# Slot comparison and input moments moved to step 1, input statistics to step 15, in a pipelined attention and expert kernel

### What is the reference?

```python
x = x + xattn(layernorm(x), ctx, q_w, q_b, kv_w, kv_b, proj_w, proj_b)
x = x + ffn(layernorm(x), gate_w, gate_b, w1, b1, w2, b2)
# ffn, over all 8192 tokens:
top_l, top_i = top_k(xf @ gate_w + gate_b, 3)
gates = softmax(top_l)
oh  = one_hot(top_i.reshape(-1), E)
pos = (cumsum(oh, axis=0) * oh).sum(-1) - 1         # slot of a token in its expert
buf = zeros(E, C, D).at[fe, pos].set(xf[tok], mode='drop')
h = gelu(einsum('ecd,edh->ech', buf, w1) + b1)
y = einsum('ech,ehd->ecd', h, w2) + b2              # added to the tokens, times their gates
```

### What was edited?

On VectorE, `input_stats` is cut in two: the statistics (`bn_stats`) stay and go from step 14 to step 15; the moments (`bn_aggr`) become `input_moments`, and go to step 1 of the next iteration. The comparison that makes `hot_slot` goes from step 13 to step 1 of the next iteration, where its batch is `b5`. Both stand ahead of `normalise(v, b3, 0)`.

```diff
                     for t in range(NT):
                         v.bn_stats(stats1[:, t, :], xb[b.parity][:, t, :]).then_inc(stats1_s, 1)
+
+                def input_moments(b):
+
                     wait(dve, ln1_s, b.n * 3)
                     wait(dve, stats1_s, b.n * NT + NT)
                     settle(dve)
...
                             v.max(top[:, t, :], logit[:, t, :]).then_inc(top_s, 1)
+                    if s == 1 and b5.valid:
+
+                        wait(dve, pos_s, (b5.n + 1) * (NT * TOPK))
+                        wait(dve, tab_p, b5.n)
+                        v.tensor_tensor(hot_slot[:], pos[:].unsqueeze(3).to_broadcast([P, NT, TOPK, CAP]),
+                                        iota[:].unsqueeze(1).unsqueeze(1).to_broadcast([P, NT, TOPK, CAP]),
+                                        ALU.is_equal).then_inc(slot_s, 1)
+                    if s == 1 and nxt.valid and not starts(b1_):
+                        input_moments(nxt)
                     if s == 1 and b3.valid:
                         normalise(v, b3, 0)
...
                     if s == 7 and nxt.valid and starts(nxt):
                         input_stats(nxt)
-                    if s == 14 and nx2.valid and not starts(nx2):
+                        input_moments(nxt)
+                    if s == 15 and nx2.valid and not starts(nx2):
                         input_stats(nx2)
+                        if starts(b0):
+                            input_moments(nx2)
...
-                    if s == 13 and b4.valid:
-
-                        wait(dve, pos_s, (b4.n + 1) * (NT * TOPK))
-                        wait(dve, tab_p, b4.n)
-                        v.tensor_tensor(hot_slot[:], pos[:].unsqueeze(3).to_broadcast([P, NT, TOPK, CAP]),
-                                        iota[:].unsqueeze(1).unsqueeze(1).to_broadcast([P, NT, TOPK, CAP]),
-                                        ALU.is_equal).then_inc(slot_s, 1)
```

More of the change, by code:

```diff
@@ L924, in iteration @@
                 nxt = batch(pair, odd, -1)
-                b0, b1_, b2_, b3, b4 = (batch(pair, odd, lag) for lag in range(5))
+                b0, b1_, b2_, b3, b4, b5 = (batch(pair, odd, lag) for lag in range(6))
                 if part == "front":
-                    nxt, b1_, b2_, b3, b4 = (NONE,) * 5
+                    nxt, b1_, b2_, b3, b4, b5 = (NONE,) * 6
                 nx2 = NONE if part == "front" else batch(pair, odd, -2)
```

### What did one profiled run look like?

The page is one execution under the profiler, slowest core; times in us unless marked ns, Lnnn a source line. Parts: engine busy times, 40 slices in busy tenths (PEclk is TensorE's granted clock), DMA queues, the critical chain, the costliest instruction groups (busy, mean ns, idle before and its releaser), DMA issues. The chain is left out here.

```text
span 1281.3 us, 34888 instructions
## 1 busy us (share of the span) xinstructions
PE 1227.3 (96%) x10458; PEld 1025.0 (80%) x10458; DVE 766.0 (60%) x2413; ACT 662.7 (52%) x1573; POOL 682.8 (53%) x1039
## 2 busy tenths in 40 slices
PE   7799999999999999999999998999999999999997
PEld 6567777777777777777777666999999999999996
DVE  3668998989989898998989886112112111121111
ACT  4267666767776766777676661323323323323322
POOL 5246676677766767776776535333333433334322
PEclk9899999999999999999999999999999999999999
DMA  8346566566666656666664547999999999999992
GB/s 192 100 113 184 149 167 181 148 176 160 170 171 170 180 147 173 161 168 173 166 179 132 160 130 234 268 313 322 319 329 334 337 326 327 324 323 329 319 296 53
DMA packets 402903, 275.58 MB, mean 215 GB/s; under 512 B 25953, under 2 KB 388193, under 8 KB 402849
## 3 DMA queue, kind: packets, MB, share of 16 engines
q1 hardware_dynamic: 390560, 256.01, 70.4%
q0 software_dynamic: 12288, 18.88, 6.5%
HBM read 221.88 MB, written 52.43 MB: 214 GB/s over the span
## 5 line engine op out<-in xcount | busy, mean ns | idle before, releaser
L978 DVE TENSOR_REDUCE mx<-sm_ps 128x2 f32<-128x512 f32 x512 | 340.2, 681 | 30.6 <-PE sm_ps L503 29.8
L837 ACT ACTIVATE prob<-st_ps 128x512 f32<-128x512 f32 x512 | 291.7, 596 | 67.3 <-PE st_ps L513 65.0
L1379 POOL DMA_INDIRECT out<-prob,idx x64 | 101.9, 1592 | 250.8 <-DVE prob L1180 223.3
L503 PE MATMUL sm_ps<-k_stack,q_stack 96*128 96x256 bf16 x1024 | 199.4, 276 | 23.5 <-DVE mx L978 12.5
L513 PE MATMUL st_ps<-q_stack,k_stack 98*128 98x256 bf16 x1024 | 196.1, 273 | 1.8 <-DVE mx L978 0.6
L904 ACT ACTIVATE prob<-st_ps,b1c 128x128 f32<-128x128 f32 x256 | 73.0, 368 | 159.3 <-PE st_ps L745 159.3
L904 ACT ACTIVATE prob<-sm_ps,b1c 128x128 f32<-128x128 f32 x256 | 72.8, 368 | 157.6 <-PE sm_ps L745 157.5
L526 PE MATMUL av_ps<-prob,v_ones 128*32 128x256 f32 x2048 | 138.8, 389 | 0.0
L503 PEld LDWEIGHTS sm_ps<-k_stack,q_stack 96*128 96x128 bf16 x1024 | 82.6, 98 | 68.2 <-DVE mx L978 38.3
L1164 DVE TENSOR_SCALAR pick<-picks 128x128 fp32r (+1 forms) x64 | 14.5, 227 | 195.4 <-PE av_ps L759 97.7
L745 PEld LDWEIGHTS sm_ps<-prob,w1r 128*128 128x128 f32 x1024 | 119.3, 192 | 2.4 <-DVE prob L1162 0.8
(11 more groups left out here) (195 smaller groups left out, 2247.9 us busy)
## 6 DMA issues: line engine op xcount, KB each, us to landing
w1r<-in_L_ffn_w SPq DMA_DIRECT2D x64, 1024.0 KB, 6.8
w2r<-in_L_ffn_w SPq DMA_DIRECT2D x128, 512.0 KB, 5.3
q_dram<-q_parts SPq DMA_DIRECT2D x32, 384.0 KB, 2.8
k_dram<-k_parts SPq DMA_DIRECT2D x32, 384.0 KB, 3.2
q_stack<-q_dram SPq DMA_DIRECT2D x64, 192.0 KB, 3.4
k_stack<-k_dram SPq DMA_DIRECT2D x64, 192.0 KB, 3.2
rows_dram<-rows SPq DMA_DIRECT2D x32, 320.0 KB, 2.5
xb<-in_x SPq DMA_DIRECT2D x32, 256.0 KB, 3.6
```

Source lines behind the costliest of these rows:

```text
L503: last = mm(sm_ps[h % 2][:, t], q_stack[p][0:ROWS, h, t * P:(t + 1) * P], k_stack[p][0:ROWS, h, :], start=True, stop=True)
L837: nc.scalar.activation(prob[quad % 2][:, s % 4], st_ps[s % 2][:], ACT.Exp, scale=float(HD) ** -0.5).then_inc(prob_s, 1)
L978: v.tensor_reduce(mx[b1_.parity][:, :, s], sm_ps[s % 2][:], AX.X, ALU.max).then_inc(mx_s, 1)
L1379: g.indirect_dma_start(out_rows[:, :], bass.IndirectOffsetOnAxis(ap=idx[r][:], axis=0), y[r % YS], None, compute_op=ALU.add).then_inc(y_ou ...
```

### How long did it take before?

| | |
|---|---|
| median of 3 runs | 1279.08 us (1279.02 to 1280.92) |
| the profiled execution | 1283.64 us, span 1281.3 us |
| busy share of the span: PE, PEld | 96%, 80% |
| DVE, ACT, POOL | 60%, 52%, 53% |
| granted TensorE clock, mean | 0.991 |
| 120 to 720 us (steady pipeline): PE, DVE, POOL busy | 581.2, 543.0, 417.3 of 600 us |
| 790 to 1281 us (experts): PE, DVE busy | 480.9, 95.3 of 491 us |

### What happened to the run time?

Run time stayed within half a per cent, up by 0.29%.

| | before | after |
|---|---|---|
| median of 6 runs | 1279.17 us (1278.76 to 1281.25) | 1284.36 us (1283.28 to 1286.09) |
| ratio to before | | 1.0029, 95% interval 1.0016 to 1.0041 |
| the profiled execution, and its span | 1283.64, 1281.3 us | 1285.9, 1283.6 us |

The changed kernel is slower by 0.29%, 3.7 us by the ratio (2.0 to 5.2 us).

What follows compares the result with a forecast made beforehand. The steady period was taken as bound by the k_stack loop through VectorE's k remainder, GpSimd's split, store and load. 27 x 0.25 = +6.8 us, all else nothing, gave 1286 us, range 1277 to 1292.

Steps and rivals of the forecast that it cites:

- Fill, drain and expert stage: nothing.: Outside the steady iterations, in fill, drain and expert stage, the change adds no time.
- the slip of 0.25 us an iteration, 27 times: Steady iterations: the k remainder of step 7, then store, load and next step 0 come 0.25 us later; +6.8 us.
- the sum of records: Step 1 on VectorE: comparison and moments total 1.20 us; 0.85 fit idle time, 0.35 don't, overlap leaves about 0.25.
- VectorE had no further slack up to step 7: From step 1's reciprocal to step 7 VectorE has no further idle time, so the k remainder slips by 0.25 us.
- TensorE is not held in steps 13 to 15: Steps 13 to 15, where comparison and moments are taken out: VectorE is behind, but TensorE isn't held.
- in step 0 waits for k_stack alone: Before step 0 of steady iterations: TensorE's one gap, where the scores wait for the reloaded k_stack.
- the rival of the prediction: Steps 13 to 15: VectorE's late maxima secretly held TensorE's scores; net 0.15 us an iteration, 1275 us; chance of faster 0.18.
- The chain from the k remainder over split, store and load to the next step 0: Steady iterations: VectorE delays before step 7's k remainder pass through GpSimd's split, store and load to the scores, lengthening the period.
- Statistics in step 15 cost nothing: Step 15 on VectorE: the moved statistics add nothing, since VectorE waits for TensorE at step 0.
- the comparison beside GpSimd's x_parts subtraction: Comparison runs beside x_parts subtraction instead of hot_tok; counted as nothing, since GpSimd idles a microsecond before each split.

### Why the prediction had the direction and the size, but not the cause

The forecast was 1286 us, 6.8 us slower, in the range 1277 to 1292. Measured were 1284.36 us, ratio 1.0029 (1.0016 to 1.0041). The number fell in the range by luck: the loss was foreseen in the 27 steady iterations, by an argument that the runs refute, and lies in one instruction of the drain, the last iterations, into which no new batch enters.

**The main cause.** In the last iteration but one, the comparison that makes the slots of batch 30 stands on VectorE behind the logits of the next batch, which wait for TensorE's gate matmuls; TensorE needs the comparison right after these. So it stalls for 2.13 us. Behind the stall come, in program order, 28 filler matmuls (on zeros, written in to keep the engine busy) and then the position sums, on which the gathers of the expert stage depend. From the gates to the first expert matmul the kernel took 13.2 us before and 16.3 us after, 3.1 us more. With that one comparison back in step 13 and all else left moved, the ratio to the kernel before was 0.9999 (0.9985 to 1.0013); with that one alone moved it was 1.0019 (1.0006 to 1.0032). With that comparison late and the fillers cut from 28 to 10 the stage was 14.9 us, so nearly half of the 3.1 us came by way of the fillers.

**The step that failed: "Fill, drain and expert stage: nothing."** The prediction gave no reason for this term. In the steady iterations TensorE has the scores of four steps and other matmuls between the gates and the table, 5.5 us in the kernel before (417.34 to 422.86), and the comparison in step 1 hides behind them. Of the 32 waits that are possible at the table, the changed kernel shows 0.39 us where the loop begins, 0.34 us in iteration 34 and 2.13 us in iteration 35, both in the drain; in between there is none. In iteration 35 nothing stands between the gates and the table, so the order on VectorE alone decides.

**The second step that failed: the slip of 0.25 us an iteration, 27 times.** The forecast was that comparison and moments need 0.25 us more than VectorE's idle time before the reciprocal, and that this delay reaches the k remainder and the period. The reciprocal of step 1 slipped by 0.06 us (3.19 to 3.25 us after step 0, medians), and the k remainder not at all (12.00 in both); 23 periods took 515.4 us instead of 516.4. Two things were read wrongly. First the sum of records: 0.95 + 0.25 us against 0.85 of idle time, with 0.1 off for overlap. From start to start the two operations cost 0.86 + 0.15 = 1.01 us (421.52, 422.38, 422.53), and the two maxima of the logits before them, 0.34 us by the record, take 0.26 to the start of the comparison, so that 0.94 are free. Second, that VectorE had no further slack up to step 7: in the changed kernel ScalarE's first parts of q run from 7.02 to 7.86 us after step 0 and the q remainder starts at 7.89, in the kernel before likewise, so this instruction follows ScalarE, and a small delay ahead of it vanishes there.

**The third, without effect on the time: that TensorE is not held in steps 13 to 15, and in step 0 waits for k_stack alone.** In the kernel before, the wait ahead of step 0 ended with VectorE's last maximum in 14 of 24 iterations, and with k_stack in 10. The change brought that maximum from 0.05 us to 0.86 us ahead of step 0 (medians); after it, all 24 waits end with k_stack, and the gap is 0.54 us where it was 0.57. So the rival of the prediction, that the late maxima hold the scores, was real at this one place, but the load came at the same moment, and the relief is worth no more than the 1.0 us by which the 23 periods got shorter, in one trace each.

**What held.** The chain from the k remainder over split, store and load to the next step 0 is real. With one more comparison in step 1 of the loop's iterations (and that of batch 30 back in its old place), which cost 1.57 us at the reciprocal, the k remainder came 1.36 us later, the stretch from it to the next step 0 stayed at 10.4 us, and the kernel took 2.4% longer. "Statistics in step 15 cost nothing" held as well: with statistics and moments alone moved the ratio was 0.9999 (0.9987 to 1.0011).

**Counted as nothing, with reason or luck:** the comparison beside GpSimd's x_parts subtraction. That subtraction went from a median of 1.27 us to 1.86, and GpSimd's idle time ahead of the q split from 0.94 to 0.30 us an iteration, while the one before the k split stayed at 1.15 (medians): the cost was absorbed, but two thirds of the room for it are spent.

**Open.** In its profile the changed kernel also loses 1.2 us in the first iteration of the loop (23.5 instead of 22.4 us). There GpSimd's subtraction began before the comparison, which took 1.49 us instead of 0.94:

```profile
151.40 1.27 POOL L1263 TENSOR_TENSOR x_parts<-xT,x_parts 128x512 fp32r<-128x512 f32 x1 [1.96 <-ACT xT L799]
```

```profile
152.00 1.49 DVE L996 TENSOR_TENSOR hot_slot<-pos,iota 128x768 bf16<-128x768 f32 x1
```

That is not all of it, as the kernel with only statistics and moments moved has 23.3 us there too; the one with only batch 30's comparison moved has 22.4. Half of it comes back nearby: from step 0 of iteration 5 to that of iteration 8 it is 69.9 us in the kernel before, 70.5 in the changed one, 69.7 with only statistics and moments moved and 71.2 with only the comparisons moved. No run isolated it, and the total with all but batch 30 moved (0.9999, within 0.14%) leaves room for it or for none.

### What carries over to other kernels?

When an operation is moved later in a software pipeline, walk it through the last iterations as well as a steady one: there the work that hid it is gone, and if it now stands behind an operation that waits for the engine that will ask for it, that engine stalls. Fillers of a fixed count behind such a stall make it longer. In adding up what fits into idle time, use distances from start to start, not the lengths of the records, and look for an operation further on that starts right behind another engine's: it absorbs small slips.

### What did the runs show of the hardware?

VectorE's comparisons and GpSimd's two-input subtraction hold each other up, in either order. Medians over the loop, kernel before and changed kernel:

```profile
L1255 POOL TENSOR_TENSOR x_parts<-xT,x_parts x23: 1267/1267/1276, 174.2 to 668.3; 128x512 fp32r<-128x512 f32 x23
```

```profile
L1263 POOL TENSOR_TENSOR x_parts<-xT,x_parts x23: 1853/1862/1956, 174.9 to 668.2; 128x512 fp32r<-128x512 f32 x23
```

(least, median and greatest length in ns.) The record of the subtraction starts 0.11 to 0.22 us after that of the comparison (0.94 us long) and ends 1.13 us after its end, nearly its own whole length of 1.27 us. In the kernel with one more comparison, of 384 elements, the subtraction was running when this one came: it took 1625 ns in the median instead of 550 and ended 0.42 us after the subtraction. The Trainium skill, "SBUF — State Buffer", section "SBUF: two separate sides", has a rule that these rows agree with: the two share a pair of ports that is an exclusive lock, and the one that starts first holds it for the whole instruction, which on VectorE's side concerns, among others, operations with two SBUF inputs such as these.

TensorE's granted clock fell with the new wait. Between 789 and 796 us its mean is 1.00 (2.4 GHz) before and 0.76 after, so part of that stretch ran at the lower level of 1.2 GHz:

```profile
789.00:796.00 7.00, 6.46 (x66) 5.29 (x64) 5.14 (x29) 0.59 (x2) 2.53 (x7) 1.00 0.56 177
```

```profile
789.00:796.00 7.00, 5.40 (x44) 4.53 (x45) 3.98 (x20) 0.59 (x2) 2.54 (x7) 0.76 0.44 141
```

In steps of 1 us, the clock of the changed kernel is 0.98 from 789 to 790, where TensorE is idle (788.47 to 790.60), 0.50 in each of the three that follow, 0.81 from 793 to 794 and 1.00 from there on:

```profile
790.00:791.00 1.00, 0.40 (x4) 0.41 (x5) 0.97 (x6) 0.36 (x2) 0.00 (x0) 0.50 0.93 281
...
793.00:794.00 1.00, 1.00 (x9) 0.82 (x8) 0.05 (x1) 0.00 (x0) 1.00 (x4) 0.81 0.02 8
```

It fell while TensorE was idle and rose again while it ran matmuls. The same 28 filler matmuls took 3.22 us before and 4.28 after. The Trainium skill, "TensorE: Matmul & The Clock Gate", section "What's actually happening", says that the throttled state is the default and that activity lifts it; these rows agree with it.
